# Content-adaptive 3x3 filter on 256x256x256 images: consecutive scan stages joined into one stream, and the loads at the entry of a blend stage reordered and spread over two queues

## The edit

When a scan follows a scan, the trailing gather, shift, exponent, softmax, flips and map_out of the earlier image are run within the first two units of the later one, at the same places where any other unit has the work of the units before it; TensorE no longer waits for all sums of the earlier image to be lifted before the first squeeze. At the entry of a blend that follows a scan, the SyncE queue issues the coefficient rows of the first three strips first and then two quarters of each strip, and the ScalarE queue issues the other two quarters of each, within the scan's last unit. At the entry of a blend that follows a blend, SyncE issues two quarters of each strip when the strip before in that buffer is collected, instead of four when it is turned, and ScalarE the other two.

```diff
--- before.py
+++ after.py
@@ -71,7 +71,6 @@
 QUARTERS = 4
 Q = P // QUARTERS
 QROWS = SR // QUARTERS
-QUARTER_ORDER = (0, 2, 1, 3)
 OUT_BANKS = 4
 OUT_BUFS = 3
 RING = 4
@@ -238,6 +237,7 @@
     def blocks_of(t):
         return [ZC] * GROUP if t < GROUPS - 1 else [LAST_COLS]
 
+    GATHERS_BEFORE = 2
     SPREADS_BEFORE = 2
     BLENDS_BEFORE = 2 * RING
     COLLECTS_BEFORE = OUT_BANKS
@@ -257,7 +257,7 @@
             before = order[at - 1] if at else (None, None)
             after = order[at + 1] if at + 1 < len(order) else (None, None)
             if stage == "scan":
-                scan(img, after)
+                scan(img, before, after)
             else:
                 blend(img, after, before[1] if before[0] == "scan" else None)
 
@@ -339,22 +339,22 @@
                 sp.wait_ge(cleared, 1)
             load_kw(img, 0, j)
 
-        def scan(img, after):
+        def scan(img, before, after):
             with sp.Fori(1, UNITS) as it:
                 for q in range(SLOTS):
 
                     sp.wait_ge(squeezed_up, 2 * (img * TILES + (it - 1) * SLOTS + q + 1))
                     load_tile(img, it, q)
+            if after[0] == "blend":
+                for j in range(KW_AHEAD):
+                    first_kw(after[1], j)
             for q in range(SLOTS):
 
                 sp.wait_ge(squeezed_up, 2 * ((img + 1) * TILES - SLOTS + q + 1))
                 if after[0] == "scan":
                     enter_scan(after[1], q)
                 else:
-                    load_quarters(nc.sync, after[1], 0, q, QUARTER_ORDER)
-            if after[0] == "blend":
-                for j in range(KW_AHEAD):
-                    first_kw(after[1], j)
+                    load_quarters(nc.sync, after[1], 0, q, range(QUARTERS // 2))
 
         def blend(img, after, finish):
 
@@ -374,8 +374,8 @@
                     sp.wait_ge(turned_up, group(img, s + 1))
                     enter_scan(after[1], j % SLOTS)
                 elif after[0] == "blend":
-                    sp.wait_ge(turned_up, group(img, s + 1))
-                    load_quarters(nc.sync, after[1], 0, j % SLOTS, QUARTER_ORDER)
+                    sp.wait_ge(collected, COLLECTS_BEFORE + 2 * group(img, s + 1))
+                    load_quarters(nc.sync, after[1], 0, j % SLOTS, range(QUARTERS // 2))
 
             every_strip(sp, strip)
 
@@ -410,10 +410,7 @@
 
             par, quad = divmod(k, QUADS // 2)
             pe.wait_ge(squeeze_copied, img * IMAGE_QUADS + it * QUADS + k + 1)
-            if quad == 0 and not isinstance(it, int):
-
-                pe.wait_ge(lifted, img * BLOCKS + 2 * it + par - 1)
-            elif quad == 0 and it > 0:
+            if quad == 0 and (img or not isinstance(it, int) or it > 0):
                 pe.wait_ge(lifted, img * BLOCKS + 2 * it + par - 1)
             for pair in range(2):
                 yy = quad * QUAD_ROWS + 2 * pair
@@ -451,35 +448,36 @@
                         o, probs[:, wh, g].rearrange("p h k -> p (h k)"), ident)
             last.then_inc(flipped, 1)
 
-        def unit(img, it, first=False, shifts=True, flips=True):
+        def unit(img, it, gathers=None, shifts=None, flips=None):
 
             for k in range(QUADS):
                 squeeze(img, it, k)
                 if flips and k == 2:
-                    flip(img, it - 2)
+                    flip(*flips)
                 if shifts and k == 5:
-                    shift(img, it - 1)
+                    shift(*shifts)
                 if k:
                     gather(img, it, k - 1)
-                elif not first:
-                    gather(img, it - 1, QUADS - 1)
-
-        def scan(img, after):
-            if img:
-                pe.wait_ge(lifted, img * BLOCKS)
+                elif gathers:
+                    gather(*gathers, QUADS - 1)
+
+        def scan(img, before, after):
             done = blends_before_scan(img)
             if done:
                 pe.wait_ge(banded, group(done, 0) + SPREADS_BEFORE)
                 pe.wait_ge(collected, 2 * group(done, 0) + COLLECTS_BEFORE)
-            unit(img, 0, first=True, shifts=False, flips=False)
-            unit(img, 1, flips=False)
+            if before[0] == "scan":
+                prev = before[1]
+                unit(img, 0, (prev, UNITS - 1), (prev, UNITS - 1), (prev, UNITS - 2))
+                unit(img, 1, (img, 0), (img, 0), (prev, UNITS - 1))
+            else:
+                unit(img, 0)
+                unit(img, 1, (img, 0), (img, 0))
             with pe.Fori(2, UNITS) as it:
-                unit(img, it)
-            gather(img, UNITS - 1, QUADS - 1)
-            flip(img, UNITS - 2)
-            if after[0] == "scan":
-                shift(img, UNITS - 1)
-                flip(img, UNITS - 1)
+                unit(img, it, (img, it - 1), (img, it - 1), (img, it - 2))
+            if after[0] == "blend":
+                gather(img, UNITS - 1, QUADS - 1)
+                flip(img, UNITS - 2)
 
         def spread(img, m, j, t):
 
@@ -571,23 +569,30 @@
             nc.scalar.copy(squeezed[k % 2][:], squeeze_ps[k % 2][:].rearrange("p (y w eo) -> p y eo w", y=2, eo=WH))\
                 .then_inc(squeeze_copied, 1)
 
-        def unit(img, it, exps=True, maps=True):
+        def unit(img, it, exps=None, maps=None, strips=None):
             for k in range(QUADS):
                 copy_quad(img, it, k)
                 if maps and k == 3:
-                    map_out(img, it - 2)
+                    map_out(*maps)
+                if strips is not None and k % 2:
+                    act.wait_ge(squeezed_up, 2 * ((img + 1) * TILES - SLOTS + k // 2 + 1))
+                    load_quarters(act, strips, 0, k // 2, range(QUARTERS // 2, QUARTERS))
             if exps:
-                exponent(img, it - 1)
-
-        def scan(img, after):
-            unit(img, 0, exps=False, maps=False)
-            unit(img, 1, maps=False)
-            with act.Fori(2, UNITS) as it:
-                unit(img, it)
-            map_out(img, UNITS - 2)
-            if after[0] == "scan":
-                exponent(img, UNITS - 1)
-                map_out(img, UNITS - 1)
+                exponent(*exps)
+
+        def scan(img, before, after):
+            if before[0] == "scan":
+                prev = before[1]
+                unit(img, 0, (prev, UNITS - 1), (prev, UNITS - 2))
+                unit(img, 1, (img, 0), (prev, UNITS - 1))
+            else:
+                unit(img, 0)
+                unit(img, 1, (img, 0))
+            with act.Fori(2, UNITS - 1) as it:
+                unit(img, it, (img, it - 1), (img, it - 2))
+            unit(img, UNITS - 1, (img, UNITS - 2), (img, UNITS - 3), after[1] if after[0] == "blend" else None)
+            if after[0] == "blend":
+                map_out(img, UNITS - 2)
 
         def collect(img, m, j, t):
 
@@ -623,6 +628,9 @@
                 if not in_last(m):
                     act.wait_ge(turned_up, group(img, strip_of(m, j) + 1))
                     load_quarters(act, img, m, j + SLOTS, range(QUARTERS // 2, QUARTERS))
+                elif after[0] == "blend":
+                    act.wait_ge(turned_up, group(img, strip_of(m, j) + 1))
+                    load_quarters(act, after[1], 0, j % SLOTS, range(QUARTERS // 2, QUARTERS))
 
             every_strip(act, strip)
 
@@ -702,36 +710,31 @@
                 last = nc.vector.tensor_copy(carry[par][:, wh], ps[:, (BLOCK_ROWS + 1) * JK:SLOTS_OF_SUMS * JK])
             last.then_inc(lifted, 1)
 
-        def scan(img, after):
-            dve.wait_ge(gathered, 2 * (img * TILES + 2) + 2)
-            lift(0, True)
-            dve.wait_ge(gathered, 2 * (img * TILES + SLOTS) + 2)
-            close_row(img, 1, 1)
+        def first_block(img, it, first=False, finish=None):
+
+            dve.wait_ge(gathered, 2 * (img * TILES + it * SLOTS + 2) + GATHERS_BEFORE)
+            if not first:
+                close_row(img, 2 * it, 0).then_inc(summed, 1)
+            if finish is not None:
+                take_logits(*finish)
+            lift(0, first)
+            if finish is not None:
+                for part in range(6):
+                    softmax(*finish, part)
+
+        def second_block(img, it):
+            dve.wait_ge(gathered, 2 * (img * TILES + (it + 1) * SLOTS) + GATHERS_BEFORE)
+            close_row(img, 2 * it + 1, 1)
             lift(1)
 
-            def first_block(it):
-
-                dve.wait_ge(gathered, 2 * (img * TILES + it * SLOTS + 2) + 2)
-                close_row(img, 2 * it, 0).then_inc(summed, 1)
-                take_logits(img, it - 1)
-                lift(0)
-                for part in range(6):
-                    softmax(img, it - 1, part)
-
-            def second_block(it):
-                dve.wait_ge(gathered, 2 * (img * TILES + (it + 1) * SLOTS) + 2)
-                close_row(img, 2 * it + 1, 1)
-                lift(1)
-
-            with dve.Fori(1, UNITS - 1) as it:
-                first_block(it)
```

(17 more changed lines are left out.)

## The computation

```python
B, C, H, W = 4, 256, 256, 256          # x: (B, C, H, W) float32, K = 3, KK = 9
compressed = jnp.einsum('bchw,oc->bohw', x, w_comp)            # 256 -> 64 channels
logits = lax.conv_general_dilated(compressed, w_gen, window_strides=(1, 1), padding='SAME',
                                  dimension_numbers=('NCHW', 'OIHW', 'NCHW')) + b_gen
kw = softmax(logits, axis=1).reshape(B, H, W, K, K) * hamming2d()
kw = kw / (kw.sum(axis=(-1, -2), keepdims=True) + 1e-08)
kw = jnp.transpose(kw, (0, 3, 4, 1, 2)).reshape(B, KK, H, W)
xp = jnp.pad(x, ((0, 0), (0, 0), (1, 1), (1, 1)), mode='reflect')
agg = sum(xp[:, :, i:i + H, j:j + W] * kw[:, i * K + j][:, None] for i in range(K) for j in range(K))
return x + (x - agg)
```

## Where the time went without the edit

| | before |
|---|---|
| median of 3 runs | 2478.19 us (2473.51 to 2480.36) |
| the profiled execution's own time | 2479.89 us |
| its span in the trace | 2478.1 us |
| PE, PEld, DVE, ACT, POOL busy | 90%, 73%, 60%, 41%, 51% |
| transfers | 859.38 MB, mean 347 GB/s |
| granted TensorE clock, mean | 0.958 of full |

### One profiled run, no edit

How to read it: one execution, slowest core, us unless ns; L and a number is a source line. 1 busy time by engine, 2 the same in 40 slices (tenths; PEclk the granted TensorE clock), 3 DMA queues, 4 the chain that set the end, 5 groups by cost and what they waited for, 6 DMA issues and landing times. The chain is left out here.

```text
span 2478.1 us, 50594 instructions
## 1 busy us (share of the span) xinstructions
PE 2236.3 (90%) x16832; PEld 1806.7 (73%) x16832; DVE 1486.4 (60%) x2651; ACT 1003.8 (41%) x2145; POOL 1254.9 (51%) x1133
## 2 busy tenths in 40 slices
PE   8998999999698899999969889798988988989987
PEld 4554554455498898945559879798888977989987
DVE  1333344234486687714358768686766866877875
ACT  1222222222254455522225545454544544645554
POOL 1001999694077832259208877533977822222322
PEclk9999999999799999999989999899999998999999
DMA  9997999899799999999979999999999999999996
GB/s 389 349 348 291 348 366 376 293 378 362 169 358 367 363 356 391 376 401 364 349 181 363 383 367 339 349 361 326 385 342 353 379 338 311 375 373 362 363 358 270
DMA packets 235540, 859.38 MB, mean 347 GB/s; under 512 B 20416, under 2 KB 29632, under 8 KB 170816
## 3 DMA queue, kind: packets, MB, share of 16 engines
q1 hardware_dynamic: 122816, 437.66, 51.1%
q0 software_dynamic: 40832, 292.04, 30.0%
q10 hardware_dynamic: 71680, 126.90, 16.1%
HBM read 564.49 MB, written 292.03 MB: 346 GB/s over the span
## 5 line engine op out<-in xcount | busy, mean ns | idle before, releaser
L513 PE MATMUL bank<-band,shared 128*128 128x140 f32 x9728 | 1378.0, 293 | 28.4 <-ACT out_rows L608 23.0
L513 PEld LDWEIGHTS bank<-band,shared 128*128 128x128 f32 x9728 | 1255.0, 196 | 33.9 <-issue 20.5
L608 ACT COPY out_rows<-bank 128x420 f32<-128x420 f32 (+1 forms) x1792 | 807.7, 467 | 808.9 <-PE bank L513 651.0
L759 DVE STREAM_TRANSPOSE shared<-x_rows 128x768 f32<-128x768 f32 (+1 forms) x896 | 795.5, 888 | 0.0
L746 DVE TENSOR_TENSOR band<-bank,const_sb 128x420 f32<-128x420 f32 x768 | 443.1, 577 | 421.4 <-PE bank L498 379.1
L928 POOL TENSOR_TENSOR out_rows<-out_rows 128x504 f32<-128x504 f32 x248 | 317.0, 1278 | 589.1 <-ACT out_rows L608 581.4
L404 PE MATMUL bank<-x_rows,comp_sb 128*64 128x512 f32 x2048 | 499.9, 610 | 11.5 <-DMA x_rows<-x 10.9
L498 PE MATMUL bank<-kw_strip,spread_sb 128*128 128x126 bf16 (+3 forms) x2688 | 310.1, 223 | 163.4 <-DMA kw_strip<-coefs 106.9
L571 ACT COPY shared<-bank 128x512 f32<-128x512 f32 x256 | 149.9, 586 | 593.1 <-PE bank L404 586.7
L498 PEld LDWEIGHTS bank<-kw_strip,spread_sb 128*128 128x128 bf16 x2688 | 240.9, 104 | 192.4 <-issue 163.8
L867 POOL TENSOR_TENSOR norm<-norm,const_sb 128x16 f32<-128x16 f32 (+3 forms) x128 | 374.4, 2925 | 7.3
(11 more groups left out here) (49 smaller groups left out, 789.8 us busy)
## 6 DMA issues: line engine op xcount, KB each, us to landing
x_rows<-x SPq DMA_DIRECT2D x256, 1024.0 KB, 8.4
out<-out_rows POOLq DMA_DIRECT2D x120, 2048.0 KB, 14.2
x_rows<-x SPq DMA_DIRECT2D x288, 512.0 KB, 16.8
x_rows<-x ACTq DMA_DIRECT2D x224, 512.0 KB, 13.9
kw_strip<-coefs SPq DMA_DIRECT2D x120, 80.0 KB
planes<-map_rows ACTq DMA_DIRECT2D x96, 96.0 KB, 6.4
out<-out_rows POOLq DMA_DIRECT2D x4, 2304.0 KB, 13.5
out<-out_rows POOLq DMA_DIRECT2D x4, 1792.0 KB, 14.0
```

What stands on the lines that cost most here:

```text
L513: last = nc.tensor.matmul(o[:, :, b * ZC:b * ZC + cols], turned[r][:, b, c * P:(c + 1) * P], band[r][:, b, :, 0:cols], start=True, stop=Tr ...
L608: nc.scalar.copy(out_rows[buf][:, c, :, t * GROUP_COLS:t * GROUP_COLS + cols], blend_ps[(2 * (j * GROUPS + t) + c) % OUT_BANKS][:, 0:OR * ...
L759: nc.vector.transpose(turned[(j * GROUPS + t) % RING][:, 0:n].rearrange("p b c -> p (b c)"), bass.AP(x_rows[j % SLOTS], PAD + t * GROUP_CO ...
```

## Forecast, written ahead of the run

The prediction saw the gain where TensorE stands still between stages, with transfers close to saturated inside blends. Scan joins 20 us, entries from a scan 34 us, blend to blend 0: 54 us, 2478 - 54 = 2424 us, range 2406 to 2446.

## Timing with the edit

The edit saved 2.4% of the run time.

| | before | changed |
|---|---|---|
| median, 4 runs each | 2478.93 us | 2416.93 us (2415.34 to 2424.92) |
| ratio, 95% interval | | 0.976 (0.9734 to 0.9786): faster by 62 us |
| changed kernel run again on another chip, 4 runs | 2478.32 us | 2423.72 us, 0.9776 (0.975 to 0.9802): faster by 55 us |
| the profiled execution's own time | 2479.89 us | 2424.92 us, span 2423.1 us |

The profiled execution of the changed kernel is its slowest of four, so its trace shows 55 of the 62 us.

A forecast was written before the change was run, and what follows sets the result against it.

The forecast's parts named there:

- Two joins of scans: Scan to scan: chain shift, softmax, flip hidden under the next unit, first wait and half-clock squeezes gone; 10 us, twice: 20 us.
- Two entries from a scan: Scan to blend: TensorE's 18.5 us wait for coefficient rows and some 2 us of slow clock go; 17 us kept, twice: 34 us.
- Rows first: Scan to blend: with coefficient rows issued first, strip 0 and they should be there before the scan ends, so the wait goes.
- Blends near saturation: Inside a blend transfers are close to saturated, so not all is kept: 17 us of about 20 at each entry from a scan.
- the 14 us in which the queues stand idle after the burst: Entry from a scan: surely gained is the stretch with queues idle, 0 GB/s in the 5 us from 1280; about 14 us.
- The slow clock at the entry: Scan to blend: the clock has fallen to 0.50; some 2 us of slow clock go along with the wait.
- Entries from a blend: Blend to blend: the wait is for the sums to be taken out, which the change keeps; 0 us.
- The reason given for the 0: Blend to blend: the wait there is for the sums to be taken out, and the change keeps it.
- ScalarE's new issues in the scan's last unit: Part of the slower side: these issues hold up ScalarE's copies and the scan; end near 2486 us, chance of slower 0.02.

## Afterwards

### Why the prediction was right

The main cause of the measured 62 us is that TensorE no longer stands still where one stage hands over to the next: its busy time stayed (2236.3 us before, 2232.9 us after), and its idle time fell from 241.8 to 190.2 us, in two executions that are 55 us apart. Put in one after the other, the stream of scans took the time to 0.9933 of before, the entries from a blend to 0.9889 and the entries from a scan to 0.9776: 17, 11 and 28 us (each ratio against the kernel before on the same chip). The parts:

- **Two joins of scans, forecast 20 us: right.** With the stream of scans alone the kernel was 17 us faster (ratio 0.9933, interval 0.9905 to 0.9961, so 10 to 24 us). In the trace of the full change the last gathers of scan 2 start 24.4 us earlier, 12.2 us a join against the 10 forecast: all idle time in the join went, and the half-clock squeezes with it (the granted clock fell to 0.50 in the join before and is 1.00 throughout now).
- **Two entries from a scan, forecast 34 us: right in kind, somewhat high.** With the coefficient rows behind the quarters and all quarters in one queue, and the rest of the change kept, the kernel took 0.9889 of before, against 0.9776 for the whole change on another chip: 28 us, uncertain by about 9. TensorE's wait for the first coefficient rows, 18.5 and 18.1 us before, is gone. The first spread of blend 0 came 38.8 us earlier than before.
- **"Rows first" as the mechanism: sufficient, not necessary.** Both halves of the remedy were put back one at a time. With the rows first and one queue for the quarters the time is that of the full change (0.9779 against 0.9776, same chip). With two queues and the rows last, waits of 10.1 and 8.6 us stood at the two entries, and about 7 us of time came back (0.9804; the intervals overlap). So the split over two queues adds nothing that was measured once the rows go first.
- **Blends near saturation, forecast to keep 17 of 20 us at an entry: right in kind, with the floor under it wrong.** With both parts put back, TensorE waited 21.0 and 16.6 us at the two entries, 37.6 us in all, and 28 us of time are the difference, so some 5 us an entry were given back, though not by more than these ratios are uncertain. The traces point the same way, weakly: blends 0 and 1 together, each from its first spread to the start of its last multiplies, took 770.2 to 774.7 us in the three kernels whose rows came last in one queue, and 774.3 to 781.6 us in four traces with the rows first. The prediction took as surely gained the 14 us in which the queues stand idle after the burst. Of these about 15 us at each entry, 6 to 9 us are still there. It also read the queue's rate from one window, the slowest: 202 GB/s, where the four windows before it had 213 to 243.
- **The slow clock at the entry, forecast to go: wrong.** Before, twelve multiplies took 3.17 us at the entry of blend 0, at a granted clock of 0.50 (1.2 GHz), and they still take 3.17 us after, against 1.65 us in the stage. TensorE still waits there: the softmax of the scan's seventh unit, the shift and the first bands lie between the scan's last gathers and the first multiply, and the granted clock of the changed kernel was 0.50 from 620 to 630 us (0.52 in its second trace).
- **Entries from a blend, forecast 0 us: probably too low.** Putting their loads back alone gave 0.9791 against 0.9776, no difference that the runs resolve. But the two kernels that differ only in these loads and have the slow entries from a scan stand at 0.9933 and 0.9889, 11 us apart, with intervals that just overlap, and their traces, level at the first spread of blend 1, end 10.2 us apart. From the first spread of blend 1 to the start of the last multiplies of blend 3, the three traces with the old loads take 1185.3 to 1186.9 us and the five with the new ones 1169.4 to 1184.9 us. The reason given for the 0 does hold: the first multiplies of blends 2 and 3 waited 8.6 and 11.1 us for ScalarE before, and 10.4 and 11.1 us after. Where in the blends the time is saved stays open.
- **ScalarE's new issues in the scan's last unit, feared to hold up its copies: no cost seen.** In the whole trace TensorE's gathers waited 1.0 us for these copies, against 0.4 us before.

The spread of the changed kernel's own medians, 2416.93 and 2423.72 us on two chips, is as large as the miss of the forecast of 2424 us. That the sum of 54 us came so near has some luck in it: the joins and the entries from a scan measured 45 us of it, and the entries from a blend, put at nothing, seem to have brought the rest.

One cost was not seen ahead. TensorE now waits 4.76 us for the probabilities at the end of scan 2, against 1.54 us before, and 3.2 of the 24.4 us that the joins gained are lost there. Start and us of two VectorE instructions in the changed kernel (one row, x2; the pair, below), with what GpSimd does around them (timeline of all engines):

```profile
605.61 2.14 POOL L914 TENSOR_TENSOR pieces<-weighed,const_sb 128x1170 bf16<-128x1170 f32 x1
...
607.83 2.26 POOL L916 TENSOR_TENSOR coef<-weighed,pieces 128x1170 f32<-128x1170 f32 x1
607.91 4.79 DVE L653 TENSOR_TENSOR logits<-logits,shared 128x288 f32<-128x288 f32 x2
...
610.16 2.23 POOL L918 TENSOR_TENSOR pieces<-coef,const_sb 128x1170 bf16<-128x1170 f32 x1
```

and the same two in the kernel before, where GpSimd had finished that work before the last unit of the scan:

```profile
632.29 0.83 DVE L645 TENSOR_TENSOR logits<-logits,shared 128x288 f32<-128x288 f32 x2
```

The scan ends 24 us earlier and its last unit now meets the end of GpSimd's coefficient work. No run was made to test this, but the other traces bear it out. In the kernel with two queues and the rows last, GpSimd's last tensor_tensor happened to end at 605.02 us, before the pair started at 607.03 us; the pair took 0.83 us and TensorE waited 2.13 us. In two other kernels the pair took 2.84 and 2.86 us and the wait was 2.81 and 2.83 us; where it took 4.46 to 4.82 us, the wait was 4.43 to 4.79 us. So the meeting costs up to about 2.6 us of waiting, and whether it happens changes from one kernel to the next with the same scans.

### What to carry to other kernels

At the hand-over between two stages, list what the first instruction of the next stage needs, and issue that first; a few hundred KB behind a burst of 8 MB cost TensorE 18 us here. A trailing chain of small dependent steps belongs under the next stage's first work, even if the next stage is another image. When two remedies act on one wait, test them apart and together: here either one alone brought most of the gain. Where transfers are near saturation, do not count a removed wait at its full length: here 37.6 us of waiting cost 28 us of time, uncertain by about 9. And a part that is forecast to bring nothing still wants a look at its own stage in the traces: the time of the whole kernel did not resolve it.

### What the runs showed of the hardware

A VectorE tensor_tensor with both inputs in SBUF took up to 2.66 us (2.60 us in the kernel before) where its median is 0.46 us; the two in the listing above, beside GpSimd's tensor_tensors, took 4.79 us together. The Trainium skill, "SBUF — State Buffer", section "Who interferes with whom", says that a VectorE instruction with two SBUF inputs contends with a GpSimd instruction that reads SBUF, over a shared port pair that it calls an exclusive lock. By that rule, each of the two waits for a GpSimd instruction of 2.2 us to end, and the trace agrees: the GpSimd instructions around them end at 610.09 and 612.39 us, the pair at 612.70 us.

The quarters of 32 partitions moved faster from two queues: with the coefficient rows behind them, two queues carried 318 GB/s in the last window of 5 us before the rows landed (330 in the one ahead of it, where small stores of planes may share), and in the kernel before, one queue carried 237, 265 and 226 GB/s. The Trainium skill, same page, section "Can I just issue two DMAs to hit both halves?", gives a gain of 6% for two concurrent transfers on partition halves and says that issuing from several engines does not help. Here it is 318 against a mean of 243 GB/s, 31% more, and the measurement decides for these transfers of quarters. The two kernels also issue the quarters in a different order, so the runs do not show that the second queue alone is the reason. It did not move this kernel's time once the rows went first. The windows (bounds in us and length, busy us and instructions of PE, PEld, DVE, ACT and POOL, granted clock, DMA share, GB/s), first with two queues, then of the kernel before:

```profile
620.00:625.00 5.00, 0.46 (x1) 0.00 (x0) 1.65 (x4) 0.00 (x0) 0.00 (x0) 0.50 0.99 330
625.00:630.00 5.00, 0.00 (x0) 0.00 (x0) 0.00 (x0) 0.00 (x0) 0.00 (x0) 0.50 1.06 318
```

```profile
645.00:650.00 5.00, 0.00 (x0) 0.00 (x0) 1.04 (x3) 0.00 (x0) 0.00 (x0) 0.50 1.07 237
650.00:655.00 5.00, 0.00 (x0) 0.00 (x0) 0.00 (x0) 0.00 (x0) 0.00 (x0) 0.50 1.07 265
655.00:660.00 5.00, 0.00 (x0) 0.00 (x0) 0.00 (x0) 0.00 (x0) 0.00 (x0) 0.50 1.08 226
```
